# Second layer of a graph network: weighted rows scattered in order of source block, and summed from there in a loop of their own

## The chip, the cores and the metric

The kernel is written in Bass for one Trainium2 chip and runs on one of its cores. The metric is the device time of one execution in microseconds; lower is better.

## The reference

Two message-passing layers over one graph of N = 12,500 nodes and E = 400,000 edges, 128 channels, float32. The edges come sorted by `dst`; `src` is random.

```python
edge_index = jnp.stack([src, dst])
x = _layernorm(x + _L0_gnn_ref(x, node_vec, edge_weight, edge_attr_64, edge_index, ...), axis=-1)
x = _layernorm(x + _L1_gnn_ref(x, src, dst, edge_weight, L1_gnn_W, L1_gnn_b), axis=-1)

def _L1_gnn_ref(x, rows, cols, vals, W, b):
    gathered = vals[:, None] * x[cols]
    agg = jax.ops.segment_sum(gathered, rows, num_segments=N_NODES)
    return jnp.einsum('nc,oc->no', agg, W) + b
```

`_L0_gnn_ref` is edge attention with two heads: for each edge it takes q of its `dst`, k and v of its `src`, adds a projection of 64 edge attributes and 32 cosines of a time difference, and takes the softmax over the edges of each `dst`. The second layer takes for each edge the row of x at `dst`, times the edge's weight, and adds it to the sum of node `src`.

## The kernel before

Nodes lie in NB = 98 blocks of 128, edges in 3125 tiles of 128. Five engines run their own programs and meet at semaphores; every loop is written as a software pipeline in which each engine works on a step some places ahead.

**Setup.** Three edge arrays are turned into `tables` (per tile: a column each of src, dst, weight) in 25 table rounds of PE, ACT and DVE. Then 14 groups of 7 node blocks are projected to q, skip, k and v and written to HBM (`nodes` on DVE, `project` on PE). After that SP loads `took` (a slice of the tables for each step) and POOL's gathers may begin.

**First layer.** 880 steps (`STEPS`) of four tiles. SP issues five or six loads a step, POOL gathers the k/v rows of `src` with four indirect DMAs (line 556), PE, DVE and ACT do the attention. The results are normalised by `close0` into `acc`, which stays in SBUF.

**Second layer.** 808 steps (`STEPS1`) of G = 4 pairs of a tile and a node block of `dst`. Since the edges are sorted by `dst`, the rows of x that a tile needs lie in one block of `acc` in SBUF; a one-hot matrix picks them by a matmul. The sums go to `src`, anywhere. In each step:

- `take1` (ACT) copies the tile's columns from `tables`; `rel_stage` (DVE) makes dst relative to the block.
- `row1_stage` (PE) and `same_stage` (DVE) find which edges of a tile share their `src`; `weight_stage` (DVE) makes the weighted one-hot; `mix_stage` (PE, ACT) multiplies the two, so that each edge's row already holds the sum over its tile's edges with the same `src`.
- `twin_stage`, `spare_stage` and `place_stage` (DVE) send all but one of such edges to a spare row.
- `sum1_stage` (PE) multiplies with `acc`, `rows_out` (ACT) copies to `sum_ring`.
- `scatters` (POOL, lines 594 to 603) issues four indirect DMAs that add in HBM, each into a copy of the sums of its own:

```python
for g in range(G):
    wait(pool, s_scat[g], 16 * st.s)
    pool.nop(nofuse=True)
    pool.indirect_dma_start(part_d[g], bass.IndirectOffsetOnAxis(ap=idx[:, k, g:g + 1], axis=0),
                            sum_ring[:, k, g, :], None, compute_op=ALU.add).then_inc(s_scat[g], 16)
```

The four copies are cleared by SP beside the first layer (220 DMAs of 128 KB).

**Closing.** `close1` loads the four copies in 14 groups of 448 KB each, adds and transposes them on PE (`turned_sums`), multiplies with W1, adds the bias and x, normalises and stores.

## Time and profile before

| what | value |
|---|---|
| median of 3 runs | 11817.63 us (11812.22 to 11823.01) |
| the profiled execution | 11810.74 us, span 11808.9 us |
| granted TensorE clock, mean | 0.751 |
| busy: PE, PE weight loads | 7640.1 us (65%), 6883.9 us (58%) |
| busy: DVE, ACT | 7000.9 us (59%), 4241.3 us (36%) |
| busy: POOL | 9201.2 us (78%) |
| HBM read, written | 924.83 MB, 279.22 MB |

The profile is of one execution. Its span runs from the first to the last instruction. Busy times leave out register, branch, semaphore and DMA-issuing instructions of the sequencers, but an indirect DMA on POOL counts as busy while POOL writes its descriptors. The granted clock is a share of 2.4 GHz. DMA share is the mean busy share of the core's 16 DMA engines.

### The profile page before, as it was taken

How to read it: one execution, taken by the hardware profiler on the slowest of the kernel's cores; microseconds unless marked ns; L12 is line 12 of the kernel's file. 1: busy time of each engine (PE TensorE's matmuls, PEld its weight loads, DVE VectorE, ACT ScalarE, POOL GpSimd, SP SyncE). 2: the span in 40 equal slices, each digit the busy share in tenths (PEclk: the TensorE clock that was granted, in tenths of full speed). 3: DMA queues.
4: the chain of work that ended last, by engine and by line, in shares of the span. 5: the costliest groups of instructions: out<-in, count | busy, mean ns of one | idle time of the engine just before them, and what ended most of it. 6: DMA issues, size and time to landing. Idle time of an engine off the chain costs nothing.

```text
span 11808.9 us, 211645 instructions
## 1 busy us (share of the span) xinstructions
PE 7640.1 (65%) x44603; PEld 6883.9 (58%) x44604; DVE 7000.9 (59%) x23275; ACT 4241.3 (36%) x13862; POOL 9201.2 (78%) x7204
## 2 busy tenths in 40 slices
PE   5777777777777777774555555555555555555555
PEld 2667667666766766763555555555555555555555
DVE  4888888888888888888333333333333333333334
ACT  1555555555555555553222222222222222222221
POOL 1777777777777777773888888888888888888884
PEclk8888888888888888887666666666666666666667
DMA  6666666666766766762333333333333333333336
GB/s 188 177 178 177 179 180 177 179 176 177 181 176 176 180 175 178 181 176 67 35 35 35 35 35 35 35 35 35 35 35 35 35 35 34 35 35 35 35 35 127
DMA packets 1699863, 1209.78 MB, mean 102 GB/s; under 512 B 749995, under 2 KB 1471983, under 8 KB 1699023
## 3 DMA queue, kind: packets, MB, share of 16 engines
q0 software_dynamic: 634368, 675.42, 35.8%
q1 hardware_dynamic: 1013840, 503.68, 16.3%
q10 hardware_dynamic: 51072, 25.69, 0.8%
q14 instruction: 557, 4.56, 0.1%
q8 instruction: 26, 0.43, 0.0%
HBM read 924.83 MB, written 279.22 MB: 102 GB/s over the span
## 4 chain that ended last, share of the span: by engine, by line
POOL 36%; DMA 26%; issue 23%; PE 7%; DVE 6%; DVEq 2%; POOLq 0%; ACT 0%; SPq 0%; ACTq 0%
DMA part_scratch<-kve,idx 23%; POOL part_scratch L603 20%; POOL kv L556 14%; DMA kv<-kv_scratch,took 2%; PE bank L697 2%; DVE y_all L1136 1%; PE bank L688 1%; PE bank L730 1%; PE bank L678 1%; DVEq L371 1%; POOL feat L568 1%; DVE ohT L1129 1%; PE bank L670 1%; DVE turns L1108 1%; DMA kv_scratch<-kv 1%
## 5 line engine op out<-in xcount | busy, mean ns | idle before, releaser
L603 POOL DMA_INDIRECT part_scratch<-kve,idx x3232 | 5136.6, 1589 | 1056.9 <-issue 872.0
L556 POOL DMA_INDIRECT kv<-kv_scratch,took x3520 | 3731.8, 1060 | 1281.7 <-issue 1213.3
L755 PE MATMUL bank<-ident,kv 128*128 128x128 f32 x3232 | 751.0, 377 | 2405.1 <-DVE ohT L1358 2315.9
L1384 DVE TENSOR_TENSOR idx<-kv,twins 128x4 int32<-128x4 f32 x808 | 131.5, 163 | 3636.9 <-DMA part_scratch<-kve,idx 3636.9
L755 PEld LDWEIGHTS bank<-ident,kv 128*128 128x128 f32 x3232 | 487.7, 187 | 2582.8 <-ACT kv L934 2231.7
L853 ACT ACTIVATE wv<-tables,weights 128x65 f32<-128x65 f32 x7040 | 1771.5, 337 | 4.1 <-PE bank L697 4.1
L765 PE MATMUL bank<-ohT,oh 128*128 128x128 f32 x6464 | 1643.0, 434 | 150.5 <-DVE oh L1350 145.3
L765 PEld LDWEIGHTS bank<-ohT,oh 128*128 128x128 f32 x6464 | 1406.7, 321 | 425.7 <-DVE oh L1350 360.9
L941 ACT ACTIVATE oh<-bank 128x512 f32<-128x512 f32 x808 | 482.9, 598 | 3262.5 <-PE bank L765 3262.5
L697 PE MATMUL bank<-wv,oh 128*128 128x130 f32 x7040 | 1143.3, 313 | 391.8 <-DVE acc L1269 384.0
L775 PE MATMUL bank<-acc,oh 128*128 x6464 | 1383.8, 387 | 0.0
L775 PEld LDWEIGHTS bank<-acc,oh 128*128 128x128 f32 x6464 | 1349.3, 307 | 0.0
L697 PEld LDWEIGHTS bank<-wv,oh 128*128 128x128 f32 x7040 | 1016.8, 221 | 508.0 <-issue 426.6
L688 PE MATMUL bank<-qb,ohT 128*128 128x128 f32 x7040 | 1086.7, 305 | 0.4 <-DVE y_all L1136 0.4
L860 ACT ACTIVATE featT<-bank 96x512 f32<-96x512 f32 x880 | 521.7, 593 | 1552.5 <-PE bank L670 1547.8
L688 PEld LDWEIGHTS bank<-qb,ohT 128*128 128x128 f32 x7040 | 1020.1, 223 | 0.7 <-issue 0.6
L678 PE MATMUL bank<-We,featT 96*128 96x128 f32 x7040 | 998.2, 288 | 0.7 <-ACT featT L860 0.7
L947 ACT ACTIVATE kve<-bank 128x512 f32<-128x512 f32 x808 | 482.5, 597 | 1426.4 <-DMA part_scratch<-kve,idx 1402.0
L678 PEld LDWEIGHTS bank<-We,featT 96*128 96x128 f32 x7040 | 936.8, 207 | 1.1 <-ACT featT L860 1.1
L1350 DVE TENSOR_SCALAR oh<-irow,rel_dst,kv 128x128 f32<-128x128 f32 x3232 | 909.4, 349 | 0.0
L1117 DVE TENSOR_TENSOR tables<-kv,bank 128x512 f32<-128x512 f32 x880 | 597.3, 679 | 353.6 <-PE bank L678 351.4
L670 PE MATMUL bank<-ident,feat 128*96 128x128 f32 x3520 | 609.8, 301 | 300.6 <-ACT feat L866 271.7
(166 smaller groups left out, 9672.2 us busy)
## 6 DMA issues: line engine op xcount, KB each, us to landing
kve<-nodes_scratch SPq DMA_DIRECT2D x880, 256.0 KB
feat<-in_edge_attr_dram SPq DMA_DIRECT2D x880, 96.0 KB
kv<-kv_scratch,took POOLq DMA_INDIRECT x3520, 2.8
qb<-q_scratch SPq DMA_DIRECT2D x880, 64.0 KB
part_scratch<-kve,idx POOLq DMA_INDIRECT x3232, 3.3
part_scratch<-zrow SPq DMA_DIRECT2D x220, 128.0 KB
feat<-in_edge_attr_dram SPq DMA_DIRECT2D x880, 32.0 KB
kv<-part_scratch ACTq DMA_DIRECT2D x56, 448.0 KB, 5.9
```

The source lines that it names most:

```text
L556: pool.indirect_dma_start(kv[:, k, g, :], None, kv_d, bass.IndirectOffsetOnAxis(ap=took[:, j, g, 0:1].bitcast(I32), axis=0)).then_inc(s_ga ...
L603: pool.indirect_dma_start(part_d[g], bass.IndirectOffsetOnAxis(ap=idx[:, k, g:g + 1], axis=0), sum_ring[:, k, g, :], None, compute_op=ALU. ...
L670: op = pe.transpose(featT_ps[:, g * P:(g + 1) * P], feat[:, k, g, :], ident[:, :])
L678: op = pe.matmul(e_ps[st.k % 2][:, g * P:(g + 1) * P], featT[:, st.k % 2, g * P:(g + 1) * P], We1[:, :], start=True, stop=True)
L688: op = pe.matmul(q_ps[st.k % 2][:, g * P:(g + 1) * P], ohT[:, r, g * P:(g + 1) * P], qb[:, r, :], start=True, stop=True)
L697: op = pe.matmul(agg_ps[st.k % 2], oh[:, st.k % QS, g, :], wv[:, st.k % 2, g, :, :].rearrange("p h c -> p (h c)"), start=(g == 0), stop=(g ...
L755: op = pe.transpose(banks[0][:, g * P:(g + 1) * P], taken[:, st.k, 0, g:g + 1].to_broadcast([P, P]), ident[:, :])
L765: op = pe.matmul(banks[1][:, g * P:(g + 1) * P], oh[:, r, g, :], same[:, r, g, :], start=True, stop=True)
L775: op = pe.matmul(banks[2 + st.k % 2][:, g * P:(g + 1) * P], mix[:, r, g * P:(g + 1) * P], acc[:, bass.ds(places[g], C)], start=True, stop= ...
L853: op = act.activation(wv[:, st.k % 2, g, h, :], vR[:, st.k, g, h, :], ACT.Copy, scale=weights[:, st.k // ROUND, g, st.k % ROUND, h:h + 1])
L1117: dve.tensor_tensor(vR[:, st.k, :, :, 0:CH], kv[:, st.k % KS, :, C:2 * C].rearrange("p g (h c) -> p g h c", h=HEADS), e_ps[st.k % 2][:, :] ...
L1350: op = dve.tensor_scalar(oh[:, r, g, :], irow[:, :], rel_dst[:, k, g:g + 1], taken[:, k, 2, g:g + 1], ALU.is_equal, ALU.mult)
```

## The change

The sums in HBM are given up. The weighted row of each edge (128 channels and the edge's `src` as a 129th number, 516 bytes) is written by a plain indirect DMA into `msg_d`, to the place that the edge would have if all edges were sorted by the block of their `src` (128 nodes; the order within a block is that of the edges). A second loop reads the rows back in that order, 256 at a time, and adds each 256 into its block's sums, which lie in SBUF (`acc1`, an arena that the first layer's buffers use before).

- **Ahead of the first layer**: `src` goes twice into the tables (as integer and as float), the block of each edge is written to `blk_d` in bf16, and a histogram of the edges over the blocks is made by DVE (one-hots of 16 and 7 digits, in 25 chunks of 128 tiles) and PE; its running sum gives the first place of each block (`jump`) and the step at which the second loop goes to the next block (`at_seg`). The clearing of the four copies goes.
- **First loop of the second layer** (808 steps): SP loads the blocks of 512 edges as a row on 98 partitions (`row_load`); DVE compares them with the partition number (`in_blk_stage`), counts by a running sum over 512 columns (`count_stage`) and masks (`found_stage`); PE adds over partitions and turns (`rank_stage`), ACT writes the places to `ring_t` (`posw_stage`), from which `take1` now reads. The products `mix` and `same` and the twins go; the one-hot is made transposed from PSUM (`onehot1_stage`), and ACT applies the weight in `rows_out`, one copy for each tile. `pick_stage` and `place_stage` send edges of another block of `dst` to a trash row. The four scatters of a step no longer wait for those of the step before.
- **Second loop** (70 rounds of 8 times 3 sums): SP loads 256 rows (`seg_loads`, 129 KB, six buffers), ACT makes `src` relative (`seg_rel_stage`), DVE makes the one-hot (`seg_onehot`), PE multiplies (`agg1_stage`, two products), DVE adds to `acc1` (`seg_add`).
- **Closing**: `close1` reads `acc1` in place of four loads and `turned_sums`.

`turns_of(begin, per, loops, tiles, blocks)` plans in which rounds sums may begin. Here begin = loops = 101 and it gives one turn over all 3125 tiles, 1660 sums.

The diff, cut to its core:

```diff
+def turns_of(begin, per, loops, tiles, blocks):
+    found, first, step = [], 0, 0
+    while first < tiles:
+        i = begin + step // per
+        end = tiles if i >= loops else min(32 * (i - 5), tiles)
+        steps = -(-(end - first) // 2) + blocks - 1
+        found.append((first, end - first, step, steps))
+        first, step = end, step + steps
+    return found
...
+    BEGIN = STEPS1 // UNROLL1
+    PER = SEGMENT * UNROLL1
+    TURNS = turns_of(BEGIN, PER, STEPS1 // UNROLL1, TILES, NB)
+    RING1, MT, BR = 4, 6, 3
-        part_d = [nc.dram_tensor(f"part_scratch{g}", (CLEAR * (STEPS // UNROLL0) * P, C), F32).ap() for g in range(G)]
+        msg_d = nc.dram_tensor("message_scratch", (TRASH + RING1 * G * P, C + 1), F32).ap()
+        blk_d = nc.dram_tensor("block_scratch", ((PAIRS + CHUNK) * P,), BF16).ap()
...
+        def second(eng, body):
+            body(-1, True, False)
+            body(0, True, False)
+            with eng.Fori(1, LOOPS1 - 1) as i:
+                body(i, True, False)
+            body(LOOPS1 - 1, True, False)
+            body(LOOPS1 - 1, False, True)
+            body(LOOPS1, False, True)
+            with eng.Fori(LOOPS1 + 1, ENDS - 1) as i:
+                body(i, False, True)
+            body(ENDS - 1, False, True)
...
# SP
+            sp.wait_ge(s_hist, 3)
...
+            sp.wait_ge(s_tab, 2)
...
-                for part in part_d:
-                    sp.dma_start(part[...], zrow[:, :].unsqueeze(1).to_broadcast([P, CLEAR, C])).then_inc(s_zero, 16)
...
-            sp.dma_start(tables[:, :, :], tables_d).then_inc(s_tback, 16)
...
+            def row_load(st):
+                wait(sp, s_inblk, st.before(KS))
+                sp.dma_start(blk_row[0:NB, st.k, :], blk_d[bass.ds(st.s * (G * P), G * P)].rearrange("(a n) -> a n", a=1)
+                             .to_broadcast([NB, G * P])).then_inc(s_msg[st.k], 16)
+            def seg_loads(i, k):
+                q = PER * (i - BEGIN) + SEGMENT * k
+                rows = several(mybir.EngineType.SP, seg_row_i[0:1, bass.ds(q, SEGMENT)], TRASH // 2 - P)
+                for b in range(SEGMENT):
+                    sg = Segment(Step1(i, k), b)
+                    wait(sp, s_sagg, sg.before(MT))
+                    sp.dma_start(mt[:, sg.slot(MT), :, :], msg_pairs[bass.ds(rows[b], P), :, :]).then_inc(s_took[sg.slot(MT)], 16)
+            for slot in range(RING1):
+                sp.wait_ge(s_scat[slot], 16 * G * (STEPS1 // RING1))
+            loads1(LOOPS1, False, True)
...
# POOL
+            pool.memset(acc1[:, :], 0.0).then_inc(s_acc1, 1)
                     pool.wait_ge(s_rows, st.s + 1)
                     pool.wait_ge(s_idx1, st.s + 1)
+                    pool.nop(nofuse=True)
                     for g in range(G):
-                        wait(pool, s_scat[g], 16 * st.s)
-                        pool.nop(nofuse=True)
-                        pool.indirect_dma_start(part_d[g], ..., sum_ring[:, k, g, :], None, compute_op=ALU.add).then_inc(s_scat[g], 16)
+                        pool.indirect_dma_start(msg_d, bass.IndirectOffsetOnAxis(ap=idx[:, k, g:g + 1], axis=0),
+                                                sum_ring[:, k % RING1, g, :], None).then_inc(s_scat[k % RING1], 16)
...
# PE
+                    op = pe.matmul(banks[0][:, g:g + 1], found1[0:NB, st.k % 2, g * P:(g + 1) * P], ones[0:NB, 0:1], start=True, stop=True)
+            def agg1_stage(sg):
+                pe.wait_ge(s_soh, sg.q + 1)
+                wait(pe, s_sadd, sg.before(BR))
+                for a in range(2):
+                    op = pe.matmul(banks[SEG_BANKS[sg.slot(BR)]][:, 0:P], mt[:, sg.slot(MT), a, 0:C], seg_oh[:, sg.slot(RING1), a, :],
+                                   start=(a == 0), stop=(a == 1))
+                op.then_inc(s_sagg, 1)
...
# ACT
             def rows_out(st):
                 act.wait_ge(s_sum, st.s + 1)
+                wait(act, s_scat[st.k % RING1], 16 * G * (st.use(RING1) - 1))
                 for g in range(G):
+                    act.activation(sum_ring[:, st.k % RING1, g, 0:C], banks[2 + st.k % 2][:, g * P:(g + 1) * P], ACT.Copy, scale=taken[:, st.k, g, 2:3])
+                act.activation(sum_ring[:, st.k % RING1, :, C], taken[:, st.k, :, 3], ACT.Copy).then_inc(s_rows, 1)
...
# DVE, ahead of the first layer
+            for j in range(H_CHUNKS):
+                dve.tensor_tensor(h_oh[j % 2][0][:, 0:n, :], h_lo[...].to_broadcast([P, n, 16]), irow[:, 0:16]..., ALU.is_equal)
+                dve.tensor_tensor(h_oh[j % 2][1][:, 0:n, :], h_hi[...].to_broadcast([P, n, 7]), irow[:, 0:7]..., ALU.is_equal).then_inc(s_hoh, 1)
+            dve.tensor_scalar(node_of[:, :], base_was, icol[:, 0:1], FAR, ALU.add, ALU.mult).then_inc(s_tab, 1)
...
# DVE, second layer
+                dve.tensor_scalar(in_blk[0:NB, st.k % 2, :], blk_row[0:NB, st.k, :], icol[0:NB, 0:1], None, ALU.is_equal).then_inc(s_inblk, 1)
+                dve.tensor_tensor_scan(ranks[0:NB, st.k % 2, :], ones[0:NB, 0:1].to_broadcast([NB, G * P]), in_blk[0:NB, st.k % 2, :], since,
+                                       ALU.mult, ALU.add).then_inc(s_carry, 1)
+                dve.tensor_tensor(found1[0:NB, st.k % 2, :], ranks[0:NB, st.k % 2, :], in_blk[0:NB, st.k % 2, :], ALU.mult).then_inc(s_pos, 1)
+                dve.tensor_scalar(oht1[:, st.k % RING1, :], banks[(1, 6)[st.k % 2]][:, :], icol[:, 0:1], None, ALU.is_equal).then_inc(s_woh, 1)
+            def seg_onehot(sg):
+                dve.wait_ge(s_srel, sg.q + 1)
+                wait(dve, s_sagg, sg.before(RING1))
+                dve.tensor_tensor(seg_oh[:, sg.slot(RING1), :, :], irow[:, :].unsqueeze(1).to_broadcast([P, 2, P]),
+                                  seg_rel[:, sg.slot(2 * BR), :].unsqueeze(2).to_broadcast([P, 2, P]), ALU.is_equal).then_inc(s_soh, 1)
+            def seg_add(sg):
+                here = acc1[:, bass.ds(seg_blk[sg.b // SEGMENT][sg.b % SEGMENT] * P, P)]
+                dve.wait_ge(s_sagg, sg.q + 1)
+                dve.tensor_tensor(here, here, banks[(4, 5, 7)[sg.slot(BR)]][:, 0:P], ALU.add).then_inc(s_sadd, 1)
```

## Rows read from the trace of the kernel before

**Rows 1.** Stage table: stretch, PE, PEld, DVE, ACT, POOL busy, clock, DMA share, GB/s.
```profile
230.00:5406.00 5176.00, 3775.53 (x27060) 3558.39 (x27060) 4277.12 (x9408) 2796.63 (x8799) 4029.98 (x3961) 0.85 0.68 176
5542.00:11664.00 6122.00, 3592.32 (x16120) 3140.58 (x16120) 2391.08 (x12891) 1371.49 (x4830) 5136.61 (x3232) 0.66 0.40 35
```

**Rows 2.** Timeline, POOL, first and last scatter: start, us, what [idle before].
```profile
5542.89 1.64 POOL L603 DMA_INDIRECT part_scratch<-kve,idx  x1 [72.55 <-ACT kve L947]
...
11662.34 1.56 POOL L603 DMA_INDIRECT part_scratch<-kve,idx  x1 [0.30 <-issue]
```

**Rows 3.** Costliest groups of the page, POOL: count | busy, mean ns | idle before.
```profile
L603 POOL DMA_INDIRECT part_scratch<-kve,idx x3232 | 5136.6, 1589 | 1056.9 <-issue 872.0
L556 POOL DMA_INDIRECT kv<-kv_scratch,took x3520 | 3731.8, 1060 | 1281.7 <-issue 1213.3
```

**Rows 4.** Instructions of L556 and of L603: duration ns min/median/max, first and last start.
```profile
L556 POOL DMA_INDIRECT kv<-kv_scratch,took x3520: 940/948/2132, 230.1 to 5336.4; - x196
L603 POOL DMA_INDIRECT part_scratch<-kve,idx x3232: 1557/1562/2206, 5542.9 to 11662.3; - x191
```

**Rows 5.** Timeline of POOL and DVE near 3010 us.
```profile
3010.42 1.20 DVE L1175 TENSOR_TENSOR_SCAN oh<-oh,bank 16x512 f32<-16x512 f32 x1
3010.84 1.98 POOL L556 DMA_INDIRECT kv<-kv_scratch,took  x1 [0.30 <-issue]
```

**Rows 6.** Groups by shape, DVE, 3000 to 4000 us: count | busy us, mean ns | idle.
```profile
L1158 DVE TENSOR_TENSOR oh<-irow,rel 128x512 f32<-128x512 f32 x172 | 116.5, 677 | 0.0
...
L1129 DVE TENSOR_SCALAR ohT<-kve,node_of 128x512 f32<-128x512 f32 x171 | 82.8, 484 | 0.0
...
L1105 DVE TENSOR_TENSOR feat<-feat,brow 128x512 f32<-128x512 f32 x43 | 29.8, 692 | 93.6 <-POOL feat L568 74.9 <-issue 18.8
...
L1182 DVE TENSOR_TENSOR_SCAN oh<-oh 16x512 f32<-16x512 f32 x22 | 26.5, 1205 | 0.0
```

**Rows 7.** Groups by shape, DVE and ACT, 6000 to 7000 us.
```profile
L1358 DVE TENSOR_TENSOR ohT<-bank,kv 128x512 f32<-128x512 f32 x133 | 90.8, 683 | 3.5 <-issue 3.5
...
L934 ACT ACTIVATE kv<-tables 128x3 f32 x528 | 69.6, 204 | 1.6
...
L1343 DVE TENSOR_TENSOR rel_dst<-kv 128x4 f32<-128x4 f32 x132 | 20.5, 156 | 0.0
```

**Rows 8.** Timeline, PE, four fp32 products in either loop.
```profile
3002.28 1.05 PE L688 MATMUL bank<-qb,ohT 128*128 128x128 f32 x8
6003.23 1.91 PE L775 MATMUL bank<-acc,oh 128*128 x8
```

**Rows 9.** Instructions of line 371, register loads: duration ns min/median/max.
```profile
L371 DVEq TENSOR_LOAD <-blk_i x880: 299/305/734, 347.2 to 5403.1; - x176
```

**Rows 10.** Timeline, SP's queue, first loop.
```profile
3004.10 0.29 SPq L494 DMA_DIRECT2D kve<-nodes_scratch  x1
3005.14 0.34 SPq L466 DMA_DIRECT2D took<-tables_scratch  x1
3005.67 0.33 SPq L479 DMA_DIRECT2D feat<-in_edge_attr_dram  x1
```

**Rows 11.** DMA issues: count, KB each, median us from issue to landing.
```profile
feat<-in_x_dram SPq DMA_DIRECT2D x13, 448.0 KB, 4.5
...
kv<-in_L_gnn_Wq_dram SPq DMA_DIRECT2D x1, 64.0 KB, 2.1
```

**Rows 12.** Timeline around the two loops: before the first, between them, the closing.
```profile
216.03 3.40 DVE L1086 TENSOR_REDUCE before<-acc 128x1 f32<-128x3124 f32 x1
...
230.10 1.15 POOL L556 DMA_INDIRECT kv<-kv_scratch,took  x1 [228.30 <-issue]
...
5532.85 1.88 DVE L1325 TENSOR_SCALAR acc<-featT,mv,rstd 128x128 f32 x7
...
11701.10 1.08 DVE L1401 TENSOR_TENSOR acc<-acc,b1b 128x896 f32<-128x896 f32 x1
...
11709.41 1.08 DVE L1401 TENSOR_TENSOR acc<-acc,b1b 128x896 f32<-128x896 f32 x1
```

More of the change, by code:

```diff
@@ L335, in rounds, with at1, seg, __init__ @@
             body(loops - 1)
+        def second(eng, body):
[9 more added lines that the diff above has]
+            body(ENDS - 1, False, True)
+        def at1(i, k, *stages):
+            for stage_of, ahead in stages:
+                st = Step1(i, k + ahead)
+                if exists(st, STEPS1):
+                    stage_of(st)
+        def seg(i, k, b, ahead, pairs, stage_of):
+            st = Step1(i, k + ahead)
+            first, end = (BEGIN, LOOPS1) if pairs else (LOOPS1, ENDS)
+            if not isinstance(st.s, int) or UNROLL1 * first <= st.s < UNROLL1 * end:
+                stage_of(Segment(st, b))
+        class Segment:
+            def __init__(self, st, b):
+                self.b = SEGMENT * st.k + b
+                self.q = PER * (st.i - BEGIN) + self.b
+                self.i = st.i
+            def slot(self, n):
+                return self.b % n
+            def use(self, slots):
+                return PER // slots * (self.i - BEGIN) + self.b // slots + 1
+            def before(self, n):
+                return self.q - n + 1
         def table_rounds(eng, one):
@@ new lines, in _ @@
+            ROWS_AHEAD = 10
+            sp.wait_ge(s_tdump, 16)
+            chunk_load(0)
+            for k in range(2):
+                sp.wait_ge(s_f[k], F_PARTS * (FG // 2 - 1) + 4)
+            for n in range(KS):
+                row_load(Step1(0, n))
+            sp.wait_ge(s_chunk, 16)
+            chunk_load(1)
+            for n in range(KS, ROWS_AHEAD):
+                row_load(Step1(0, n))
+            loads1(0, True, False)
+            with sp.Fori(1, LOOPS1 - 1) as i:
+                loads1(i, True, False)
@@ L801, in close1 @@
+            pe.wait_ge(s_base1, 2)
+            pe.wait_ge(s_tab1, 1)
+            pe.wait_ge(s_fdone, FG)
+            second(pe, body1)
+            pe.wait_ge(s_sadd, PER * (ENDS - BEGIN))
             def close1(i):
@@ new lines, in _ @@
+            for j, (lo, hi) in enumerate(chunks(RB)):
+                op = dve.tensor_copy(h_cnt[:, lo:hi], banks[3 + j][:, 0:hi - lo])
+            op.then_inc(s_hist, 1)
+            dve.wait_ge(s_hist, 14)
+            t_cnt, t_cum, t_mine, t_mine2 = (v.rearrange("p (r b) -> p r b", b=BINS) for v in (h_cnt, h_cum, h_mine, h_mine2))
+            own = ident[:, 0:BINS].unsqueeze(1).to_broadcast([P, NT_R, BINS])
+            for r in range(NT_R):
+                op = dve.tensor_tensor_scan(t_cum[:, r, :], ones[:, 0:BINS], t_cnt[:, r, :], 0.0, ALU.mult, ALU.add)
@@ new lines, in _ @@
+            dve.wait_ge(s_hist, 19)
+            for r, (first, _, _, _) in enumerate(TURNS):
+                m = first // CHUNK
+                dve.tensor_scalar(jump[:, m:m + 1], h_ex[:, r:r + 1], float(TURNS[r - 1][1] * P) if r else -1.0, None, ALU.add)
+            dve.tensor_scalar(h_col, h_col, 1.0 / 256, -127.5 / 256, ALU.mult, ALU.add).then_inc(s_hist, 1)
+            halves(h_col, 256, 20)
+            dve.wait_ge(s_hist, 22)
+            for r in range(NT_R):
+                op = dve.tensor_scalar(at_seg[:, r:r + 1], h_col[:, r:r + 1], float(-(-TURNS[r][1] // 2) - 1), icol[:, 0:1], ALU.min, ALU.add)
@@ L1335, in _, with in_blk_stage @@
             dve.tensor_scalar(base1, ipair, at_pair[:, 0:1], None, ALU.is_gt).then_inc(s_left, 1)
+            for r, (_, _, step, n) in enumerate(TURNS):
+                op = dve.tensor_scalar(seg_base[:, step:step + n], ipair[:, 0:n], at_seg[:, r:r + 1], None, ALU.is_gt)
+            op.then_inc(s_left, 1)
             with dve.Fori(1, FG // 2) as i:
                 close0(i)
+            def in_blk_stage(st):
+                dve.wait_ge(s_msg[st.k], LOADED + 16 * st.use(KS))
+                wait(dve, s_pos, st.before(2))
+                dve.tensor_scalar(in_blk[0:NB, st.k % 2, :], blk_row[0:NB, st.k, :], icol[0:NB, 0:1], None, ALU.is_equal).then_inc(s_inblk, 1)
@@ L1372, in spare_stage @@
-            def spare_stage(st):
-                j = st.k % 2
-                dve.wait_ge(s_twin, st.s + 1)
-                dve.tensor_scalar(twins[:, j, :], twins[:, j, :], 0.0, spare[:, 0:1], ALU.is_gt, ALU.mult).then_inc(s_spare, 1)
-            def place_stage(st):
-                k = st.k
-                dve.wait_ge(s_spare, st.s + 1)
-                for g in range(G):
-                    wait(dve, s_scat[g], 16 * st.before(KS))
-                dve.tensor_tensor(idx[:, k, :], taken[:, k, 0, :], twins[:, k % 2, :], ALU.max).then_inc(s_idx1, 1)
@@ new lines, in _ @@
+            dve.wait_ge(s_base1, 2)
+            dve.memset(seg_blk_i[0:1, SEGS:PER * (ENDS - BEGIN)], NB)
+            dve.memset(seg_row_i[0:1, SEGS:PER * (ENDS - BEGIN)], 0)
+            dve.memset(seg_base[:, SEGS:PER * (ENDS - BEGIN)], 0.0)
+            dve.tensor_scalar(seg_blk_i[0:1, 0:SEGS], seg_base[32:33, 0:SEGS], -1.0 / P, None, ALU.mult)
+            for first, _, step, n in TURNS:
+                op = dve.scalar_tensor_tensor(out=seg_row_i[0:1, step:step + n], in0=ipair[96:97, 0:n], scalar=float(first * P // 2),
+                                              in1=seg_base[96:97, step:step + n], op0=ALU.add, op1=ALU.add)
```

554 lines of the change are left out of this document (374 added, 180 removed).

## Prediction

> **What bounds the kernel now.** I read the page of the profile first, then the stages one by one. The stage table [rows 1] shows the two stretches that matter: the first layer's edge loop (230 to 5406 us) and the second layer's (5542 to 11664 us); 145 us of closing follow. The reader should compare POOL with the others: in the second loop it is busy 5136.6 of 6122 us, while PE, DVE and ACT are busy 3592, 2391 and 1371 us, and the DMA engines work at a 0.40 share and move 35 GB/s. The 1056.9 us of idle time ahead of the scatters [rows 3], mostly put down to "issue", is no free time either: between two scatters POOL always stands about 0.30 us [rows 2].
>
> Is it the descriptors or the landing? The chain of waits names the landing of scatters often, because scatter g of one step waits for scatter g of the step before. The end of the loop settles it [rows 2]: the last scatters have no work of other engines beside them and still take 1.56 us plus 0.30 us. The whole loop is 808 steps of four, from 5542.89 to 11663.90 us: 6121 us, 7.58 a step, 1.894 a scatter; 1.589 + 0.305 by the mean [rows 3], 1.557 + 0.305 at the least [rows 4]. So POOL, writing descriptors for accumulating scatters, sets the pace, and PE, DVE and ACT all wait for it.
>
> The first loop has the nearest relative of the new operation, a plain indirect gather: 940 ns at the least, 948 in the median, 2132 at most [rows 4], with the same 0.30 us between two. That loop is bound by POOL too (5176 us for 880 steps).
>
> **The change, part by part.** It trades one loop for two in series. First 808 steps of four plain scatters, each 128 rows of 516 bytes, to places given by a counting sort; then 1,660 sums (padded to 70 x 24 = 1680), each over 256 rows read back in order. `turns_of` gives a single turn, because its first round already lies at `loops`: nothing of the second loop runs beside the first.
>
> *Price of a plain scatter.* No row shows one. Below lies the gather's 0.948 us, above the accumulating scatter's 1.557. A gather and a plain scatter both name 128 rows and copy them unchanged; I take the gather's price. Four are 4 x (0.948 + 0.305) = 5.01 us, if nothing disturbs POOL.
>
> *What DVE does to POOL.* Something does disturb it. One gather that begins inside a DVE scan of 1.20 us takes 1.98 us [rows 5]. The gather's mean is 1060 ns [rows 3], 112 over the median. Suppose that a descriptor write is held up when it meets a DVE instruction which reads two SBUF operands (or a fast SBUF tensor_scalar) and waits for that one to end. The mean delay is then the sum of squared durations over twice the step. Per step of 5.88 us there are one L1158, one L1129, a quarter each of L1105 and two like it (angle's three), and two scans in eight steps [rows 6]: 0.458 + 0.234 + 3 x 0.479/4 + 2 x 1.452/8 = 1.41 us², over 11.8 is 0.120 us. The trace has 0.112, 0.93 of it, and I trust this form. The new step has on DVE one scan over 512 columns (1.20 us), `found_stage` (0.677), `in_blk_stage` (bf16, taken as 0.25, at most the 0.484 of L1129) and three 4-column operations of 0.156 [rows 6, 7]: 1.44 + 0.46 + 0.06 + 0.07 = 2.03 us². Four scatters a step of length T give T = 5.01 + 0.93 x 4 x 2.03/(2T), so T = 5.68. 808 x 5.68 = 4589 us against 6121: **-1532 us**.
>
> The Trainium skill, "SBUF — State Buffer", section "Who interferes with whom", says that a VectorE instruction with two SBUF inputs contends only with GpSimd's reads, and infers that descriptor writing needs the write interface, which only the two-port modes hold. By that rule in_blk_stage alone would delay the scatters; the step would be nearer 5.05 us. That is the third rival below. The gather at the scan [rows 5] speaks against it so far.
>
> *Is POOL still last in that loop?* DVE: 1.20 + 0.68 (`onehot1_stage`, from PSUM, as L1358) + 0.68 + 0.25 + 3 x 0.156 = 3.3 us. PE: four fp32 products as L775 (8 instructions, 1.91 us at 1.2 GHz [rows 8]), rank products of as many weight loads, at most 1.9, and four bf16 ones, under 0.6: 4.4. ACT: four copies of 128 columns (estimated at 0.3) and seven small ones at 0.2 [rows 7] are 2.6, with the register load of 0.31 [rows 9] and its masks about 3.5. The longest loop across engines (DVE rel, PE, ACT take1, DVE rel) is 4.4 + 3.5 spread over two steps. All are under 5.68, so POOL stays last. The mix and same products, the twins and the wait for the other scatter's landing go; their cover was POOL, so they give nothing.
>
> *The sums.* Four things could set the pace of one sum. SP: of each three, a register load and an issue (3004.10 to 3005.14: 1.04 us) and two further issues at 0.53 [rows 10], with an index step 2.2 us, so 0.73 each. DVE: 4 columns take 0.156 us and 512 take 0.677 [rows 6, 7], so a column 1.02 ns; 256 columns of one-hot and 128 of addition are then, less 0.07 of overlap each, 0.35 + 0.22 us, and a third of a 0.305 load [rows 9]: 0.67, before register steps. PE: four instructions, half of what [rows 8] show: 0.53 at 2.4 GHz and 0.96 at 1.2. The six buffers: issue 0.34, landing, ACT 0.20, one-hot 0.42, product 0.96, handovers 0.3. For the landing of 129 KB I interpolate between 64 KB (2.1 us) and 448 KB (4.5 us) [rows 11]: 2.5. That is 4.7 us for six sums, 0.79 each. With paces of 0.67 to 0.79 that wait for one another in order I take 0.88: 1680 x 0.88 = **+1478 us**. Bounds: 0.67 and, with a landing of 4.5 us, 1.1. The DMA load (132 KB in 0.88 us, 150 GB/s) is below the 176 GB/s of [rows 1].
>
> *Ahead of the first loop.* SP's first took load now waits for `s_tab` 2, and behind it in SP's queue are all loads of the loop, so also POOL's gathers. DVE does the histogram ahead of it: seven passes over 3128 columns, three at the 3.40 us of L1086 [rows 12] and four fast ones at 2.2 (0.484 us for 512 columns [rows 6] and 0.156 for 4 make 0.65 ns a column): 19, with overlap 18; then 24.4 chunks of 2048 + 896 columns. At 1.08 us for 896 columns [rows 12] and 1.02 ns for each further one that is 2.26 + 1.08 less overlap, 3.25 a chunk: 80 us. Some 25 small dependent steps and two copies: 7. The first gather goes from 230.1 to 219.5 + 105 + about 3.5 us of load and landing: +98. One more ACT copy in each of 25 table rounds (about 0.25 each) and a larger dump: +8. **+106 us**. SP's wait for `s_hist` 3 stands ahead of the node loads, but its three passes lie under PE's broadcast products. The 220 clearing DMAs beside the first loop go; POOL, not DMA, bounds that loop: 0.
>
> *Between the loops.* The last close-out instruction begins at 5532.85 [rows 12] and the first scatter at 5542.89 [rows 2]. New: integer tables of the segments on one partition (5 us) and a pipeline nine steps deep instead of three, about 2.5 us a step on DVE where 8 us now lie: **+21 us**. POOL's memset of 12,672 columns and the dropped reload of the tables (with its cast) cancel roughly; both lie beside DVE's close-out.
>
> *From scatters to sums:* SP waits for the landing of all scatters, then one load's landing and the first chain of four engines: **+8 us** (a first read after the last scatter is needed in both kernels).
>
> *The closing.* Fourteen groups at 8.3 us (11701.10 to 11709.41 [rows 12]), bound by PE's four-fold sums and the 448 KB loads, become DVE's own work of about 7.2 us (bias, two additions, statistics, normalisation), and of the 29 us outside the groups, the first four loads above all, some 7 stay: 145 to 14 x 7.2 + 7 = 108, **-37 us**.
>
> Sum: 106 + 21 - 1532 + 8 + 1478 - 37 = +44 us on a span of 11808.9, 11,853. The profiled execution was 11810.7 and the median of the three runs 11817.6, 8.7 over the span: 11,862, or **11,860 us**, +0.4%. Two large terms nearly cancel, so the sign hangs on small errors in either.
>
> **The rivals.**
> 1. *Late landings in the sums.* If a 129 KB load lands as late as a 448 KB one, six buffers give 1.1 us a sum: +370, 12,230. For it: six loads in flight share the queues. Against: 2.1 us for 64 KB.
> 2. *Sums at DVE's busy time.* 0.67 each, -353: 11,507, faster than before. It decides if landings stay under 2.5 us and register steps hide under the instructions. Against: SP alone needs 0.73.
> 3. *Scatters not held up by DVE.* 5.07 us a step, -493: 11,367. For it: accumulating scatters lose 32 ns only. Against: [rows 5].
> 4. *The price is the scatter's, not the addition's.* Then a plain scatter takes 1.557 us, the loop stays at 6121 us and nothing pays for the sums: 13,392. For it: both write to HBM by a list. Against: an addition must read its target first, which is a reason for more descriptor work.
> The change could also do nothing of what it says only if the sums ran beside the scatters; the single turn excludes it.
>
> **How the numbers follow.** Chances: forecast 0.42 (own range 11,650 to 12,100, from T of 5.5 to 5.9 and sums of 0.79 to 1.0 us), rival 1 0.21, rival 2 0.13, rival 3 0.13, rival 4 0.11. The range 11,450 to 12,450 leaves out rival 4 and most of rival 3, a little under 2 in 10 with what other cases spill. A difference under 0.2% (24 us) cannot be told from none. Faster: rivals 2 and 3 and 0.12 of the forecast's own spread, 0.38; same 0.08; slower 0.54.
>
> **What the changed profile would show.** Plain scatters of 0.95 us at the least and 1.1 in the mean, a step of 5.7, over 4.6 ms; long scatters where they meet a scan. After it a stretch without POOL of about 1.48 ms, no engine over 90% busy. First gather near 336 us. Closing near 108 us. I am wrong if the least scatter is over 1.1 us, if ACT or DVE idles less than POOL in the first of the two loops, or if a sum takes more than 1.0 us or less than 0.75.

## The result: 5.5% slower, and the profile after

The changed kernel takes 12,464.1 us (median of 8 runs, 12,462.7 to 12,469.5) against 11,815.5 us (8 runs, 11,810.8 to 11,827.4) in the same session: ratio 1.0548, 95% interval 1.0537 to 1.0560. Forecast were 11,860 us and 11,450 to 12,450: the time lies 14 us outside the range, and the forecast of the likeliest case misses by 604 us. The direction, slower, had the larger chance, 0.54; whether that was more than luck is taken up below.

First the groups of the page that answer to [rows 3], and then the two engines that took POOL's place: line, engine, what, count | busy, mean ns of one | idle time before and who ended it.

```profile
L758 POOL DMA_INDIRECT kv<-kv_scratch,arena x3520 | 3734.0, 1061 | 1384.5 <-issue 1309.5
L805 POOL DMA_INDIRECT message_scratch<-ohT,idx x3232 | 3111.4, 963 | 2226.2 <-ACT ohT L1180 1428.9
L1692 DVE TENSOR_TENSOR featT<-y_all,kv 98x512 f32<-98x512 f32 x808 | 559.3, 692 | 2374.2 <-PE bank L977 2374.2
...
L985 PE MATMUL bank<-ident_b,kv 128*128 128x128 bf16 x3232 | 490.6, 307 | 1776.6 <-DVE kv L1697 1776.6
```

A scatter costs 963 ns, no longer 1589. But POOL now stands idle for 2226 us ahead of its scatters, 1429 us of it until ACT's last copy of their rows (L1180), where before it only stood in the gaps of 0.30 us, 985 us in all. `found_stage` (L1692, DVE) waits 2374 us for PE's rank products (L977), and PE's `row1_stage` (L985) waits 1777 us for DVE's `rel_stage` (L1697): each of the two engines waits for the other. The stages, to set beside [rows 1] (stretch, PE, PEld, DVE, ACT, POOL busy, clock, DMA share, GB/s), and the scatters' durations, beside [rows 4]:

```profile
5662.00:10905.00 5243.00, 3356.73 (x16088) 3081.18 (x16088) 2492.71 (x5719) 1526.90 (x8854) 3111.00 (x3232) 0.50 0.18 57
10910.00:12365.00 1455.00, 1057.74 (x6720) 878.36 (x6720) 1008.63 (x3357) 497.41 (x1678) 0.00 (x0) 1.00 0.57 152
...
L805 POOL DMA_INDIRECT message_scratch<-ohT,idx x3232: 952/958/1496, 5661.6 to 10903.2; - x191
```

PE, the busiest engine in the first row, is busy for 0.64 of the stretch. That points to a loop between engines: each has room, and none may go on. TensorE's granted clock is 0.50 there, its lower level of 1.2 GHz, and 1.00 in the sums.

Where the time went, each term as the prediction cut it (us):

| term | forecast | measured |
|---|---|---|
| ahead of the first gather | +106 | +98.3 (230.1 to 328.4) |
| from first gather to first scatter | +21 | +20.4 (5312.8 to 5333.2) |
| 808 steps of scatters | -1532 (5.68 each) | -878 (5242.6; 6.49 each) |
| last scatter to first sum | +8 | +5.7 |
| 1680 sums | +1478 (0.88 each) | +1454.9 (0.866 each) |
| closing | -37 | -48.9 (145.0 to 96.1) |
| sum | +44 | +652.0 |

The span went from 11,808.9 to 12,460.9, which is the same 652.0. One term, the scatters' step, holds 654 of the error of 608; the others give back 46.

One step of the loop, from the timeline of the changed kernel (start, us, what, idle time before):

```profile
7004.84 0.69 DVE L1692 TENSOR_TENSOR featT<-y_all,kv 98x512 f32<-98x512 f32 x1 [3.03 <-PE bank L977]
...
7005.52 1.28 DVE L1685 TENSOR_TENSOR_SCAN y_all<-ones,y_all,kv 98x512 f32<-98x512 f32 x1
...
7006.72 0.14 DVE L1697 TENSOR_TENSOR kv<-kv 128x4 bf16<-128x4 f32 x1
...
7006.91 0.61 PE L985 MATMUL bank<-ident_b,kv 128*128 128x128 bf16 x4 [2.28 <-DVE kv L1697]
...
7007.09 0.96 POOL L805 DMA_INDIRECT message_scratch<-ohT,idx  x1 [1.74 <-ACT ohT L1180]
...
7007.66 2.07 PE L995 MATMUL bank<-acc,oh 128*128 x8
...
7009.53 1.71 PE L977 MATMUL bank<-ones,featT 98*128 98x1 f32 x8
...
7011.27 0.69 DVE L1692 TENSOR_TENSOR featT<-y_all,kv 98x512 f32<-98x512 f32 x1 [2.78 <-PE bank L977]
```

Read it as a circle. `found1` has two slots, so `found_stage` (L1692) of one step waits until PE has read the slot in the rank products of the step two places before; PE does those last in the round that it has just ended. On DVE `rel_stage` (L1697) stands behind the product and the scan (L1685), which it does not need. PE's next round begins with `row1_stage` (L985), which needs `rel_stage`, and goes on with `sum1_stage` (L995, from 7007.66) and the rank products (from 7009.53 to 7011.24). From 7004.84 to the next such start at 7011.27 are 6.4 us (6.49 in the mean): 2.1 of DVE and 4.3 of PE, one after the other, handovers included. The scatters that begin the step at 7007.09 take 4 x 1.26 = 5.05 us of that, and POOL waits for the rest.

### The profile page after: what moved, and what is told of

It is laid out like the page before. It is cut to its first block, busy times and chain, and to the rows that moved or that the text cites. A ratio compares the mean times of both kernels' runs of the same rounds, so it can differ in the third digit from the quotient of the medians.

```text
span 12460.9 us, 254996 instructions
## 1 busy us (share of the span) xinstructions
PE 8461.4 (68%) x50940; PEld 7688.2 (62%) x50941; DVE 8235.2 (66%) x19557; ACT 4888.5 (39%) x19583; POOL 7182.7 (58%) x7204
## 4 chain that ended last, share of the span: by engine, by line
PE 34%; issue 27%; POOL 14%; DVE 10%; SPq 7%; DVEq 4%; DMA 3%; ACT 0%; POOLq 0%; ACTq 0%
PE bank L995 13%; POOL kv L758 13%; PE bank L977 10%; PE bank L985 4%; SPq L684 4%; SPq L499 2%; DMA kv<-kv_scratch,arena 2%; PE bank L914 2%; DVE y_all L1456 1%; DVEq L356 1%; PE bank L905 1%; PE bank L1006 1%; DMA kve<-message_scratch 1%; PE bank L895 1%; DVE kv L1697 1%
## 5 line engine op out<-in xcount | busy, mean ns | idle before, releaser
L758 POOL DMA_INDIRECT kv<-kv_scratch,arena x3520 | 3734.0, 1061 | 1384.5 <-issue 1309.5
L805 POOL DMA_INDIRECT message_scratch<-ohT,idx x3232 | 3111.4, 963 | 2226.2 <-ACT ohT L1180 1428.9
L1692 DVE TENSOR_TENSOR featT<-y_all,kv 98x512 f32<-98x512 f32 x808 | 559.3, 692 | 2374.2 <-PE bank L977 2374.2
L1080 ACT ACTIVATE arena<-arena,weights 128x65 f32<-128x65 f32 x7040 | 1771.4, 337 | 4.4 <-PE bank L914 4.4
L995 PE MATMUL bank<-acc,oh 128*128 x6464 | 1670.8, 440 | 93.5 <-issue 8.4
L985 PE MATMUL bank<-ident_b,kv 128*128 128x128 bf16 x3232 | 490.6, 307 | 1776.6 <-DVE kv L1697 1776.6
L995 PEld LDWEIGHTS bank<-acc,oh 128*128 128x128 f32 x6464 | 1437.4, 327 | 303.4 <-issue 303.4
L977 PEld LDWEIGHTS bank<-ones,featT 98*128 98x128 f32 x6464 | 1475.6, 333 | 90.7 <-issue 89.9
L977 PE MATMUL bank<-ones,featT 98*128 98x1 f32 x6464 | 1378.5, 335 | 90.5 <-DVE featT L1692 89.7
L914 PE MATMUL bank<-arena,oh 128*128 128x130 f32 x7040 | 1163.0, 317 | 380.5 <-DVE acc L1589 374.7
L985 PEld LDWEIGHTS bank<-ident_b,kv 128*128 128x128 bf16 x3232 | 278.9, 131 | 1842.8 <-DVE kv L1697 1156.9
L1006 PE MATMUL bank<-feat,kve 128*128 128x128 f32 x6720 | 1057.8, 300 | 427.6 <-DVE feat L1729 420.6
L914 PEld LDWEIGHTS bank<-arena,oh 128*128 128x128 f32 x7040 | 1034.9, 225 | 496.8 <-issue 415.2
L905 PE MATMUL bank<-arena,ohT 128*128 128x128 f32 x7040 | 1093.9, 307 | 0.0
L905 PEld LDWEIGHTS bank<-arena,ohT 128*128 128x128 f32 x7040 | 1029.3, 224 | 0.2 <-issue 0.2
L1179 ACT ACTIVATE ohT<-bank,kv 128x128 f32<-128x128 f32 x3232 | 906.1, 361 | 7.2 <-DMA message_scratch<-ohT,idx 6.3
L1685 DVE TENSOR_TENSOR_SCAN y_all<-ones,y_all,kv 98x512 f32<-98x512 f32 x707 | 903.0, 1277 | 0.0
```

The costliest lines, as they stand in the source:

```text
L758: pool.indirect_dma_start(kv[:, k, g, :], None, kv_d, bass.IndirectOffsetOnAxis(ap=took[:, j, g, 0:1].bitcast(I32), axis=0)).then_inc(s_ga ...
L805: pool.indirect_dma_start(msg_d, bass.IndirectOffsetOnAxis(ap=idx[:, k, g:g + 1], axis=0), sum_ring[:, k % RING1, g, :], None).then_inc(s_ ...
L905: op = pe.matmul(q_ps[st.k % 2][:, g * P:(g + 1) * P], ohT[:, r, g * P:(g + 1) * P], qb[:, r, :], start=True, stop=True)
L914: op = pe.matmul(agg_ps[st.k % 2], oh[:, st.k % QS, g, :], wv[:, st.k % 2, g, :, :].rearrange("p h c -> p (h c)"), start=(g == 0), stop=(g ...
L977: op = pe.matmul(banks[0][:, g:g + 1], found1[0:NB, st.k % 2, g * P:(g + 1) * P], ones[0:NB, 0:1], start=True, stop=True)
L985: op = pe.matmul(banks[(1, 6)[st.k % 2]][:, g * P:(g + 1) * P], rel1[:, st.k, g:g + 1].to_broadcast([P, P]), ident_b[:, :], start=True, st ...
```

## Experiments

Eleven further kernels ran. "Step" is the time of the scatters' loop divided by its 808 steps, "mean" the mean duration of one scatter. Each ratio is to the kernel before in the same session: 11,819.4 us for e1 to e4, 11,813.1 for e5 to e8, 11,790.4 for e9 to e11. So differences of times across these groups are uncertain by up to 29 us; the steps are taken from the traces.

| kernel | median us | ratio to before, 95% | step us | mean ns | sums after the last scatter, us |
|---|---|---|---|---|---|
| changed kernel | 12464.1 | 1.0548 [1.0537, 1.0560] | 6.488 | 963 | 1454.9 |
| e1_rel_first | 11618.7 | 0.9838 [0.9821, 0.9854] | 5.432 | 1053 | 1455 |
| e2_rank_first | 11712.0 | 0.9909 [0.9893, 0.9926] | 5.558 | 1085 | 1455 |
| e3_both_orders | 11569.1 | 0.9786 [0.9770, 0.9802] | 5.380 | 1040 | 1453 |
| e4_before_plain | 9810.6 | 0.8302 [0.8288, 0.8316] | 5.083 | 961 | none |
| e5_both_six | 11499.4 | 0.9737 [0.9721, 0.9754] | 5.411 | 1048 | 1366 |
| e6_overlap | 10948.2 | 0.9271 [0.9256, 0.9287] | 5.522 | 1076 | 733 |
| e7_plain_scan | 10373.6 | 0.8784 [0.8769, 0.8798] | 5.787 | 1142 | none |
| e8_plain_mult | 9980.2 | 0.8452 [0.8438, 0.8466] | 5.304 | 1018 | none |
| e9_overlap_50 | 10797.9 | 0.9156 [0.9140, 0.9171] | 5.578 | 1090 | 532 |
| e10_overlap_only | 12085.6 | 1.0248 [1.0231, 1.0265] | 6.917 | 970 | 734 |
| e11_overlap_40 | 10712.1 | 0.9085 [0.9070, 0.9101] | 5.615 | 1099 | 415 |

### Opening the loop: e1, e2, e3

The theory was the circle above; the rivals were that ACT's copies or PE's own work set the 6.5 us. e1 cuts the circle on DVE, e2 shortens it on PE by the 2.1 us of `sum1_stage`, e3 does both. Nothing is computed otherwise.

```diff
# e1_rel_first, DVE
-                        at1(i, k, (onehot1_stage, 2))
+                        at1(i, k, (onehot1_stage, 2), (rel_stage, 3))
...
-                        at1(i, k, (rel_stage, 3), (in_blk_stage, 9), (pick_stage, 1))
+                        at1(i, k, (in_blk_stage, 9), (pick_stage, 1))
# e2_rank_first, PE
-                        at1(i, k, (row1_stage, 3), (sum1_stage, 1))
+                        at1(i, k, (row1_stage, 3), (rank_stage, 6))
...
-                        at1(i, k, (rank_stage, 6))
+                        at1(i, k, (sum1_stage, 1))
```

> The changed kernel with one move: on DVE rel_stage stands ahead of found_stage and the running sum in each step. Theory (a loop of one step over two engines): DVE's found waits for PE's rank of the step before, PE's row1 waits for rel, and rel stands behind found and the scan, so PE (4.5 us) and DVE (2.1 us) take turns, 6.5 us a step. The move opens the loop; then POOL is last, with 5.68 us a step if DVE's instructions hold up its descriptors (11,810 us) and 5.05 if they do not (11,300). Rival, ACT's rows_out or PE's own work sets 6.5 us: the time stays near 12,460.

> The changed kernel with another move: on PE the rank products stand ahead of the four products with acc. The loop over two engines keeps its order but is shorter by the 2.07 us of sum1: row1 0.61, rank 1.71, found 0.69, scan and rel 1.4, handovers 0.4 make 4.8 us, under POOL's own pace. Theory of the loop: as with the first move, 11,300 to 11,810. Rival, PE's own work or ACT: unchanged, 12,460.

> Both moves together. If either alone brings POOL to its own pace, the two together bring nothing more (within 50 us of the better one). If the better one is above 11,400 with POOL without idle time, its surplus over 5.05 us a step is the hold-up by DVE and shows as scatters over 1.2 us that overlap a scan.

The step falls from 6.49 to 5.43, 5.56 and 5.38 us, between the 5.05 and 5.68 that the expectations named; e3 is 50 us under e1, the most that it was given. In all three POOL's idle time in the loop is 985 us, 3232 gaps of 0.305 and no more: POOL is last again, and these kernels are 1.6%, 0.9% and 2.1% faster than the one before. The chain of waits of e1, 7000 to 8000 us (engine, line waited at <- by whom: us in total, times, longest), shows it beside that of the changed kernel:

```profile
ACT kv L1163 <- PE bank L977: 705.2, 153, 4.8
DVE featT L1692 <- PE bank L977: 456.1, 154, 3.1
PE bank L985 <- DVE kv L1697: 340.4, 154, 2.3
POOL message_scratch L805 <- ACT ohT L1180: 257.0, 153, 2.0
```

```profile
ACT ohT L1179 <- DMA message_scratch<-ohT,idx: 541.2, 175, 5.9
DVE kv L1697 <- ACT kv L1172: 375.3, 181, 4.7
PE bank L985 <- DVE kv L1697: 220.6, 140, 3.8
POOL message_scratch L805 <- issue: 196.7, 645, 0.3
```

The first fence is the changed kernel: nobody waits for POOL. The second is e1: ACT waits for the scatters' landings to refill `sum_ring` (L1179), the others wait behind ACT, and POOL's idle times are its own gaps: none is over 0.3 us. PE's clock stays at 0.50 in e1's loop too, so the clock was not what the reordering changed.

### The price of the addition: e4

The kernel before without the addition in its scatters; rows overwrite each other, so its output is not the sums.

```diff
-                                sum_ring[:, k, g, :], None, compute_op=ALU.add).then_inc(s_scat[g], 16)
+                                sum_ring[:, k, g, :], None).then_inc(s_scat[g], 16)
```

> The kernel before with the additions in HBM taken out of its scatters: the same 3232 scatters overwrite instead of adding, so the sums are not those of the reference; all waits stay. If the 1.557 us are the price of the addition, each takes about 0.95 and a step 5.0 to 5.7 us (second loop 4,100 to 4,600 us, total 9,800 to 10,300), unless the wait for the landing of the step before then comes last. If they are the price of any scatter, the time stays at 11,815.

The scatter falls from 1589 ns in the mean to 961, the step from 7.58 to 5.08 us, and the kernel by 17%. POOL's idle time stays near its gaps (1003 us). The difference between 1.557 and 0.952 us at the least is the addition's, not that of writing by a list:

```profile
L603 POOL DMA_INDIRECT part_scratch<-kve,idx x3232: 952/958/1840, 5551.2 to 9657.5; - x191
```

### What holds a scatter up: e7, e8

With the loop open, 10 to 20% of the scatters took over 1.2 us: all 324 of e3's began while DVE ran the scan (231) or `found_stage`'s product (93). In e7 one scan over 512 columns (1.22 us), in e8 one product of two fp32 operands in SBUF (0.68 us) is added to each step of e4, with an output that nobody reads; as in e4, the output of the whole kernel is not the sums.

```diff
# e7_plain_scan; more is a spare tile of 128 x 512
+                dve.tensor_tensor_scan(more, ones[:, 0:1].to_broadcast([P, G * P]), acc[:, 0:G * P], 0.0, ALU.mult, ALU.add)
# e8_plain_mult
+                dve.tensor_tensor(more, acc[:, G * P:2 * G * P], acc[:, 0:G * P], ALU.mult)
```

> The kernel before with plain scatters (e4), and one more VectorE scan of 512 columns in each step, whose output nobody reads. Theory (a scatter that begins while the scan runs waits for the scan's end): with 1.28 us of scan in a step of 5.1, about a quarter of the scatters meet it and lose half of it each: mean 0.96 to about 1.06 to 1.12, the step 5.08 to 5.5 to 5.7, 10,150 to 10,300. Rival (the long scatters of e1 to e3 wait for something else, such as their own indices): mean 0.96 and 9,810 as e4, since VectorE has 2.1 us of room in a step.

> As e7, with a product of two fp32 operands in SBUF, 512 columns, in the place of the scan. Theory (any VectorE operation with two operands in SBUF holds a scatter that begins in it): 0.6 us a step, an eighth of the scatters, half of it each: mean 1.0, the step 5.15 to 5.25, 9,870 to 9,950. Rival (only the scan does): 9,810 as e4.

Both hold scatters up, e7 a little more than forecast (5.79 us a step against 5.5 to 5.7), e8 too (5.30 against 5.15 to 5.25). DVE had room in both (busy for 0.70 and 0.67 of the loop), and POOL's idle time stays at its gaps, 985 and 997 us, so that the added time lies in the scatters themselves. Not all of it is the added instruction's: in e7 805 scatters begin in the scan and take 1600 ns in the mean, and 805 begin in `weight_stage`'s `tensor_scalar` (L1350, 0.34 us, SBUF to SBUF), which the new rhythm puts there, and take 1055. The timelines, DVE and POOL, of e7, of e3 (three stretches) and of e8:

```profile
7004.64 1.22 DVE L1372 TENSOR_TENSOR_SCAN wv<-ones,acc 128x512 f32<-128x512 f32 x1
7005.01 1.61 POOL L603 DMA_INDIRECT part_scratch<-kve,idx  x1 [0.30 <-ACT kve L947]
```

```profile
7004.21 1.28 DVE L1685 TENSOR_TENSOR_SCAN y_all<-ones,y_all,kv 98x512 f32<-98x512 f32 x1
7004.32 1.95 POOL L805 DMA_INDIRECT message_scratch<-ohT,idx  x1 [0.30 <-issue]
...
7014.58 0.69 DVE L1692 TENSOR_TENSOR featT<-y_all,kv 98x512 f32<-98x512 f32 x1
7015.04 1.07 POOL L805 DMA_INDIRECT message_scratch<-ohT,idx  x1 [0.30 <-issue]
...
7036.84 0.96 POOL L805 DMA_INDIRECT message_scratch<-ohT,idx  x1 [0.30 <-issue]
7036.88 1.28 DVE L1685 TENSOR_TENSOR_SCAN y_all<-ones,y_all,kv 98x512 f32<-98x512 f32 x1
```

```profile
7006.27 0.68 DVE L1372 TENSOR_TENSOR wv<-acc 128x512 f32<-128x512 f32 x1
7006.64 1.15 POOL L603 DMA_INDIRECT part_scratch<-kve,idx  x1 [0.30 <-issue]
```

Each time the scatter ends some 0.8 us after the DVE instruction in which it began: 7004.32 + 1.95 = 7006.27, and the scan ended at 7005.49. But the scatter that began at 7036.84, 0.04 us ahead of a scan, took 0.96. The trace of e3 has 101 scatters that begin in the 0.05 us ahead of a scan, and none of them is held (959 ns in the mean). So only an early part of a scatter is held, and once past it a scan costs nothing. DVE is not held in return: e3's 807 scans take 1270 to 1333 ns.

The Trainium skill, "SBUF — State Buffer", section "Who interferes with whom", says that a VectorE instruction with two SBUF inputs contends with a GpSimd instruction that reads SBUF, and infers that descriptor writing is not touched by it. The prediction's third rival made of this that such scatters go free. They do not (1.95 us beside 0.96), and there the measurement decides. The first half of what the Trainium skill says would fit if a scatter reads its list `idx` from SBUF at its start and that read is what waits, and the second half if the writing behind the read goes on untouched; both are my inference from the times, not shown by themselves.

### The sums' pace: e5

e3 with the row numbers of six sums read into registers at once, every second step of the sums' loop.

```diff
-                q = PER * (i - BEGIN) + SEGMENT * k
-                rows = several(mybir.EngineType.SP, seg_row_i[0:1, bass.ds(q, SEGMENT)], TRASH // 2 - P)
+                if k % 2 == 0:
+                    q = PER * (i - BEGIN) + SEGMENT * k
+                    seg_rows[:] = several(mybir.EngineType.SP, seg_row_i[0:1, bass.ds(q, 2 * SEGMENT)], TRASH // 2 - P)
+                rows = seg_rows[SEGMENT * (k % 2):SEGMENT * (k % 2 + 1)]
```

> Both reorderings of e3, and SyncE reads six row numbers into registers every second step of the sums loop instead of three in each. Theory: the sums go at SyncE's pace, 0.67 us for the register load and three issues 0.575 us apart, 2.5 us for three sums; half of the loads gone is some 0.33 us less in 2.6, so 0.76 a sum instead of 0.866 and 1680 of them give back about 180 us: 11,390. Rival: ring buffers, the landing of the transfer (2.07 us) and TensorE's chain are as long, and the sums stay at 0.86: 11,569 as e3.

0.813 us a sum, where the theory had 0.76 and the rival 0.866: the register loads cost half of what the theory gave them. The waits of e5's sums, 10500 to 11000 us, name the others, the landing first:

```profile
ACT kv L1194 <- DMA kve<-message_scratch: 234.8, 427, 1.8
DVE arena L1741 <- PE bank L1010: 137.7, 203, 1.2
PE bank L1010 <- DVE feat L1733: 127.6, 210, 1.1
```

Which part of these 234.8 us is the issue and which the landing was not taken apart.

### Sums beside the scatters: e6, e9, e10, e11

These let `turns_of` give two turns (e6, e10), three (e9) or four (e11), so that sums over the tiles already scattered run beside the last 39, 51 or 61 rounds of scatters. e6, e9 and e11 have e3's orders, e9 and e11 also e5's loads; e10 keeps the changed kernel's own orders. With several turns the place of a block at a turn's start must also lose the count of the turn before.

```diff
-    BEGIN = STEPS1 // UNROLL1
+    BEGIN = 62                      # e9: 50, e11: 40
...
-            with eng.Fori(1, LOOPS1 - 1) as i:
-                body(i, True, False)
-            body(LOOPS1 - 1, True, False)
+            with eng.Fori(1, BEGIN - 1) as i:
+                body(i, True, False)
+            body(BEGIN - 1, True, True)
+            body(BEGIN, True, True)
+            with eng.Fori(BEGIN + 1, LOOPS1 - 1) as i:
+                body(i, True, True)
+            body(LOOPS1 - 1, True, True)
...
+                    dve.scalar_tensor_tensor(out=jump[:, m:m + 1], in0=h_ex[:, r:r + 1], scalar=float(TURNS[r - 1][1] * P), in1=h_col[:, r - 1:r],
+                                             op0=ALU.add, op1=ALU.subtract)
```

> Both reorderings of e3, and the sums in two turns: those of the first 1,824 tiles run beside the ranks and scatters of the last 39 rounds (312 steps), with 79 more sums for the second start over the blocks; only some 780 sums are left behind the last scatter (now 1,680). Theory (the engines have room beside the scatters): the step grows from 5.38 to 6.0 to 6.5 us in those 312 steps, +200 to +350 us, and 900 sums at 0.87, 780 us, go behind the last scatter no more: about 11,050 to 11,200. Rival (VectorE becomes the bound: 3.1 us of its own work in a step, three one-hots, three additions and two register loads on top; and its products with two operands in SBUF hold the scatters up): 7.5 us or more a step, +650 us or more, so 11,450 or nothing gained.

> e6 with three turns instead of two, the first beside the last 51 rounds, and e5's register loads. Theory (GpSimd's scatters stay the bound beside the sums, as in e6, where the gaps between them stayed at 0.305 us): 444 sums are left behind the last scatter instead of 780, at 0.81 instead of 0.866, so 360 us instead of 733; the loop of scatters gets 10 to 50 us longer by the longer overlap: about 10,600 to 10,650. Rival (VectorE, near 0.75 busy beside them already, or the transfers become the bound): 10,750 or more.

> The changed kernel with e6's two turns, but with its own orders on VectorE and TensorE. Theory (the loop of a step over TensorE and VectorE paces the scatters at 6.49 us, and every one-hot, addition and product of a sum that stands in it adds to it): the last 312 steps take 7.5 to 8.5 us each, +300 to +650 us, and 900 sums of 0.866, 780 us, go from behind the last scatter: 12,000 to 12,350. Rival (the sums fill the idle time of both engines, the loop stays at 6.5): 11,690 to 11,800.

> As e9 with four turns, the first beside the last 61 rounds. Theory: 380 sums are left behind the last scatter instead of 444, -52 us, and 78 more run beside the scatters, which adds 10 to 40 us to their loop: 20 to 40 us faster than e9. Rival (VectorE's products with two operands in SBUF hold more scatters up than the sums behind them save): equal or slower than e9.

e6 is better than its theory (10,948 us against 11,050 to 11,200): the steps with sums beside them take 5.68 us, not 6.0 or more, and POOL's idle time stays 985 us, though 840 sums are left behind (1776 less 24 in each of 39 rounds), not 780. They grow by longer scatters (1115 ns in the mean against 1050 before the sums join), as the sums bring one more DVE instruction that holds scatters: 397 of e6's begin in `seg_onehot` (two operands in SBUF) and take 1138 ns in the mean. e9 missed its 10,600 to 10,650 by a count of mine: 24 sums fit in a round, so 1872 - 51 x 24 = 648 are left behind the last scatter, not the last turn's 444. Its time lies in the range of its rival, but not by the rival's cause: POOL's idle time is 985 us again, the loop of scatters grew by 46 us over e6's and a sum takes 0.82 us, all as the theory had it. e11 leaves 504 and is 86 us faster than e9, more than the 20 to 40 forecast, for the same reason. Its stages (before the sums join, with them, behind the last scatter):

```profile
5660.00:7371.00 1711.00, 1295.35 (x6366) 1225.98 (x6367) 993.58 (x2265) 626.01 (x3491) 1326.58 (x1262) 0.50 0.22 69
7371.00:10197.00 2826.00, 2334.32 (x15572) 2177.44 (x15571) 2310.42 (x6380) 1345.08 (x6828) 2225.10 (x1971) 0.80 0.50 134
10197.00:10612.00 415.00, 306.40 (x2016) 263.35 (x2016) 291.74 (x1007) 149.50 (x504) 0.00 (x0) 0.99 0.58 161
```

In the second row PE is busy for 0.83 and DVE for 0.82 of the stretch, beside POOL's 0.79 plus its gaps. TensorE's clock, 0.50 while PE stops once in each step, is 0.80 in the mean here.

e10 shows what the overlap is worth with the circle closed: 12,085.6, some 350 to 380 us faster than the changed kernel (they ran in different sessions), still 2.5% slower than before. Its last steps take 7.60 us, since every sum's work now stands in the circle. With the circle open the same overlap gives some 610 to 620 us (e3 to e6).

## Why the prediction was wrong

**The step that failed**: "The longest loop across engines (DVE rel, PE, ACT take1, DVE rel) is 4.4 + 3.5 spread over two steps ... so POOL stays last." The busy times in front of it were near or too high: DVE 3.3 us a step forecast and 3.09 measured, PE 4.4 and 4.15, ACT 2.6 and 1.89. What it missed is a loop that spans one step only: PE's rank products free a slot of `found1`, DVE's product, scan and `rel_stage` follow in DVE's order, and PE's row products wait for the last. Neither a busy time nor a chain of data shows it; it is made of two slots and two orders of issue. 2.1 + 4.3 us is more than POOL's 5.05. e1 and e2, one moved stage each, show it: the step falls by 1.06 and 0.93 us. The prediction's signs of being wrong would not have caught it: the least scatter is 0.952 us, ACT and DVE idle more than POOL, a sum takes 0.866. The engine that idles less than POOL is PE (busy 3357 us against 3111), which the signs left out.

**Price of a plain scatter**: right. 0.958 in the median against the gather's 0.948 taken, where the bounds were 0.948 and 1.557. e4 shows that rival 4 was wrong in its reason too.

**DVE holds scatters up**: the mechanism right, the size too large. The form gave 1115 ns in the mean. In the changed kernel it is 963: POOL, waiting for its rows, begins a step's scatters at nearly the same place in DVE's round every time, and of 3232 only 61 begin in the product and 30 in the scan (in e3 343 and 698). With POOL last it is 1040 to 1085 (e1 to e3), a step of 5.38 to 5.56 against the forecast 5.68. The form takes the meetings as random, the whole of an instruction as holding, and the three 4-column operations as holders. In e3 scatters that begin in a 4-column operation take 958 ns, and of the 698 that begin in the scan 467 are not held, as they begin in its first 0.1 or last 0.14 us; in e7 one scatter in each step meets the scan. That `in_blk_stage` holds scatters was right (106 of the 183 that begin in it in e3 take over 1.0 us). Rival 3, no hold-up, gives the right size for the changed kernel (963 ns) and is wrong in its reason: with POOL last, one more scan a step costs 563 us (e4 to e7).

**Sums**: the size right, 0.866 against 0.88. The 0.88 was taken over paces of 0.67 to 0.79 and not worked out from them, so its closeness is in part luck; that SP's queue has a part in it e5 shows, the rest was not tested. Rivals 1 and 2 did not come.

**Ahead of the first loop, between the loops, changeover, closing**: right within 12 us each.

**The sign**: right, but by luck. The forecast slowdown was 44 us, from prices alone; the measured 652 come from a wait that the prediction had excluded. Without that wait, with one stage moved (e1), the change gains 1.6%, on the other side of the sign. The range was too narrow because no rival was a wait between engines; all four were prices.

## What to carry to other kernels

When a change takes the slowest engine away, look for circles of one step: follow each buffer's slots and each engine's order of issue once around, add the durations on the way, and compare that sum with the new pace, not the busy times. If no engine is near its full time in a loop (here none was busy for more than 0.65) and two wait for each other, move the stage that needs nothing of its neighbours to the front of its engine's round. A second loop that follows the first in series is worth moving beside it as soon as the first has one engine as its bound and the others have room: here 1680 sums cost 1455 us behind the scatters, and e11, the fastest kernel, leaves 504 of 1968 there.
